# A decoder layer on one core: queries in two halves through self-attention, cross-attention and the feed-forward

## The chip, the cores and the metric

The kernel runs on one core of a Trainium2 chip. TensorE (PE), VectorE (DVE), ScalarE (ACT), GpSimd (POOL) and SyncE (SP) run their own instruction streams and meet at semaphores; SP, POOL and ACT also issue DMAs. The metric is the device time of one execution in microseconds, as a median over runs.

## The reference

One decoder layer in float32 with norms behind each block, on x of 1024 tokens by 128, with a context of 6404 tokens:

```python
def _L0_attn_ref(x, wq, bq, wk, bk, wv, bv, wo, bo):      # 16 heads of 8, causal
    scores = jnp.einsum('bhqd,bhkd->bhqk', q, k) * scale
    attn = jax.nn.softmax(scores + mask, axis=-1)
    out = jnp.einsum('bhqk,bhkd->bhqd', attn, v)
    return out.transpose(0, 2, 1, 3).reshape(b, t, d) @ wo + bo
...
def _L0_ffn_ref(x, Wg, W1, W2, W3, Ws1, Ws2, Ws3):        # 8 experts of 176, top 2, shared 352
    top_logits, idx = jax.lax.top_k(xf @ Wg, K)
    w = jnp.zeros((n, E), x.dtype).at[jnp.arange(n)[:, None], idx].add(jax.nn.softmax(top_logits))
    h = jax.nn.silu(jnp.einsum('tc,ech->eth', xf, W1)) * jnp.einsum('tc,ech->eth', xf, W2)
    y = jnp.einsum('eth,ehc,te->tc', h, W3, w)
    hs = jax.nn.silu(xf @ Ws1) * (xf @ Ws2)
    return y + hs @ Ws3
x = _layernorm(x + _L0_attn_ref(x, ...))
x = _layernorm(x + _L0_xattn_ref(x, ctx_1024, ctx_1024, mask, ...))   # the same, 6404 keys, a mask of columns
x = _layernorm(x + _L0_ffn_ref(x, ...))
```

## The kernel before

**Scores.** Queries and keys are split in three bf16 parts; six products of parts are stacked on 48 rows, with a row for a shift and, in cross-attention, three for the mask. A *step* is one tile of 128 keys against 512 queries of two heads (a *pair*, 8 in all): two matmuls into two PSUM banks, one exponential of 128 x 1024 by ACT (line 319) into a ring of six, and the value matmuls (line 289) with 9 columns a head, the ninth summing the weights. Score banks form three slots, so a score waits for the exponential three steps back. Values run four steps behind, two steps to a batch; a batch's four outputs lie in four 32-row quadrants of bank 6 or 7, by head and half of the queries. In self-attention the last four key tiles of a pair concern the second half of the queries only; on diagonal tiles DVE multiplies the ring by a triangle (line 347).

**Lent steps.** In cross-attention 64 of 816 steps get their exponential from DVE in eight instructions (lines 327 to 338). DVE also compares the mask's rows with the first (line 1115, 64 checks) and, under self-attention, splits the cross keys in bf16 parts (lines 1065 to 1070), which POOL stores in DRAM and SP loads again, stacked, pair by pair.

**Order.** All orders are written out by hand. For each pair all steps of both halves of the queries go through `scores_and_values`. Behind the last pair comes the tail: `normalise_heads`, `spread_pe`, `project_out`, `norm_dve`, `turn_pe`, and then either the queries of cross-attention with their bounds (`queries_pe`, `bounds_pe`, `shift_dve`, `ranges_dve`) or the router and the feed-forward. The feed-forward has 28 units of 128 hidden columns by 512 tokens: two hidden products, Silu on ACT, the gate and (22 units) the router weight on DVE, one product down. The weights are stored in DRAM and spread over partitions by SP.

## Time and profile before

| | |
|---|---|
| median of three runs | 990.33 us (990.13 to 991.21) |
| time of the profiled execution | 992.97 us |
| its span | 990.2 us |
| PE busy | 880.8 us, 89% |
| DVE busy | 816.6 us, 82% |
| ACT busy | 808.5 us, 82% |
| POOL busy | 80.1 us, 8% |

```profile
PE   6789945999999999999999999999999999937995
...
DVE  6679879788988899898889889888989888946455
ACT  3379913999999999999999999999999999902221
...
PEclk9989965999999999999999999999999999956999
```

Each digit is the busy share of a slice of 24.8 us in tenths; the last line is the granted TensorE clock. The two places where PE and ACT drop together, slices 6 and 7 and slice 36, lie behind self-attention and behind cross-attention; the feed-forward follows, where PE alone is full.

### The profile page before, as it was taken

The page shows a single profiled execution, that of the slowest core. Times are in us where ns is not written, and L with a number is a line of the kernel's source. Part 1 is how long each engine was busy: PE and PEld are TensorE (multiplying, and loading weights), DVE is VectorE, ACT ScalarE, POOL GpSimd, SP SyncE. Part 2 cuts the span into 40 slices and gives each one's busy share as a digit, 9 for nine tenths or more (in the row PEclk, how much of TensorE's full clock was granted, in tenths as well). Part 3 has the DMA queues.
Part 4 walks back from the last instruction along what each step waited for, and adds up shares of the span by engine and source line. Part 5 has one row for each costly group of instructions (what it writes and reads, how often), then busy time and mean ns, then how long its engine had stood idle before and what let it go on. Part 6 is the DMA issues. An engine that isn't in the chain of part 4 may idle for free.

```text
span 990.2 us, 15287 instructions
## 1 busy us (share of the span) xinstructions
PE 880.8 (89%) x5895; PEld 209.6 (21%) x5895; DVE 816.6 (82%) x1029; ACT 808.5 (82%) x890; POOL 80.1 (8%) x138
## 2 busy tenths in 40 slices
PE   6789945999999999999999999999999999937995
PEld 3512221111111111111111111111111111114442
DVE  6679879788988899898889889888989888946455
ACT  3379913999999999999999999999999999902221
POOL 4612100000000000000000000000000000000000
PEclk9989965999999999999999999999999999956999
DMA  7734424701211221121122113111311111131800
GB/s 246 117 99 127 140 88 102 202 33 51 82 40 34 65 74 51 48 80 44 34 60 96 34 37 91 45 34 47 109 34 34 40 48 34 34 115 31 205 0 21
DMA packets 24063, 71.98 MB, mean 73 GB/s; under 512 B 7676, under 2 KB 9868, under 8 KB 22692
## 3 DMA queue, kind: packets, MB, share of 16 engines
q0 software_dynamic: 9472, 43.93, 15.3%
q1 hardware_dynamic: 13316, 23.57, 8.8%
q10 hardware_dynamic: 1200, 3.48, 1.0%
q8 instruction: 47, 0.77, 0.3%
q14 instruction: 28, 0.23, 0.1%
HBM read 58.41 MB, written 11.38 MB: 70 GB/s over the span
## 4 chain that ended last, share of the span: by engine, by line
PE 46%; ACT 29%; issue 12%; DVE 5%; SPq 4%; DMA 3%; ACTq 0%; DVEq 0%
ACT ring L319 29%; PE ps L289 19%; PE ps L259 16%; PE ps L915 5%; PE ps L926 2%; SPq L367 1%; DVE dens L518 1%; PE ps L864 1%; SPq L376 1%; DMA b_v<-in_b_v 1%; DMA dens<-oev 1%; SPq L377 1%; PE ps L536 1%; PE ps L856 1%; SPq L728 0%
## 5 line engine op out<-in xcount | busy, mean ns | idle before, releaser
L319 ACT ACTIVATE ring<-ps 128x1024 f32<-128x1024 f32 (+1 forms) x832 | 767.1, 1042 | 35.0 <-PE ps L259 34.1
L289 PE MATMUL ps<-ring,vx_cross 128*9 128x512 f32 x3008 | 394.1, 596 | 0.5 <-ACT ring L319 0.5
L259 PE MATMUL ps<-region_q,region_k 52*128 52x512 bf16 x1632 | 293.0, 387 | 43.9 <-ACT ring L319 9.7
L259 PEld LDWEIGHTS ps<-region_q,region_k 52*128 52x128 bf16 x1632 | 69.3, 93 | 471.6 <-ACT ring L319 427.4
L337 DVE SCALAR_TENSOR_TENSOR lane<-lane,region_q 128x1024 f32<-128x1024 f32 x129 | 158.0, 1225 | 4.4
L327 DVE TENSOR_SCALAR region_q<-ps 128x1024 int32<-128x1024 f32 x64 | 78.4, 1224 | 61.7 <-PE ps L259 61.7
L337 DVE SCALAR_TENSOR_TENSOR bound_queries<-bound_queries,region_q 128x1024 f32<-128x1024 f32 x63 | 77.2, 1225 | 2.2
L289 PEld LDWEIGHTS ps<-ring,vx_cross 128*9 128x9 f32 x3008 | 44.8, 88 | 103.0 <-issue 80.7
L289 PE MATMUL ps<-ring,vx_self 128*9 128x512 f32 (+3 forms) x384 | 56.0, 504 | 5.1 <-issue 4.0
L995 ACT ACTIVATE ring<-ps 128x512 f32<-128x512 f32 (+1 forms) x28 | 16.6, 597 | 53.2 <-PE ps L915 53.2
L915 PE MATMUL ps<-xT,region_m 128*128 128x512 f32 (+1 forms) x112 | 55.5, 622 | 1.3 <-DVE wT L1184 1.3
L335 DVE SCALAR_TENSOR_TENSOR lane<-region_q 128x1024 f32<-128x1024 f32 x43 | 52.7, 1226 | 1.5
L338 DVE SCALAR_TENSOR_TENSOR lane<-lane,region_q 128x1024 f32<-128x1024 f32 x43 | 52.7, 1225 | 1.5
L331 DVE TENSOR_SCALAR region_q<-region_q 128x1024 int32<-128x1024 int32 x64 | 44.4, 694 | 2.2
L330 DVE TENSOR_SCALAR region_q<-region_q 128x1024 int32<-128x1024 int32 x64 | 44.4, 694 | 2.2
L825 POOL DMA_DIRECT2D kst_self<-in_mask x32 | 17.4, 544 | 347.1 <-DVE kst_self L1115 347.1
L825 POOL DMA_DIRECT2D yn<-in_mask x32 | 17.2, 538 | 291.3 <-DVE yn L1115 291.3
L1200 DVE TENSOR_TENSOR ring<-ps,ring 128x512 f32<-128x512 f32 x22 | 15.2, 691 | 24.5 <-ACT ring L995 24.5
L289 PE MATMUL ps<-lane,qp 128*9 128x512 f32 x172 | 33.1, 593 | 0.0
L568 ACT ACTIVATE rstd<-rstd 128x8 f32<-128x8 f32 x3 | 0.6, 208 | 39.5 <-DVE rstd L559 39.5
L1115 DVE SCALAR_TENSOR_TENSOR kst_self<-kst_self,region_m 128x801 f32<-128x801 f32 x32 | 31.6, 987 | 0.0
L1115 DVE SCALAR_TENSOR_TENSOR yn<-yn,region_m 128x801 f32<-128x801 f32 (+1 forms) x32 | 31.6, 986 | 0.0
(169 smaller groups left out, 559.5 us busy)
## 6 DMA issues: line engine op xcount, KB each, us to landing
kst_self<-in_mask POOLq DMA_DIRECT2D x32, 400.5 KB, 3.5
yn<-in_mask POOLq DMA_DIRECT2D x24, 400.5 KB, 3.5
kscr_cross<-region_k POOLq DMA_DIRECT2D x24, 204.0 KB, 3.3
region_k<-kscr_cross SPq DMA_DIRECT2D x16, 306.0 KB
kTscr<-region_m POOLq DMA_DIRECT2D x8, 408.0 KB, 4.6
region_k<-kscr_cross SPq DMA_DIRECT2D x16, 204.0 KB
region_m<-in_mask POOLq DMA_DIRECT2D x1, 3202.0 KB, 19.5
yn<-in_mask POOLq DMA_DIRECT2D x8, 398.5 KB, 5.7
```

The lines of the kernel that those rows point to most:

```text
L259: last = pe.matmul(ps[:, 2 * (k % SLOTS) + a, at:at + m], kst[n][rows, (p % 2) * pl.width + kt * P:(p % 2) * pl.width + (kt + 1) * P], qs[ ...
L289: ins = pe.matmul(ps[row:row + VW, 6 + p % 2, q0 - x * BANK:BANK], head, weights, start=piece == first if not pl.causal else kt == 0, stop ...
L319: act.activation(out, banks, ACT.Exp).then_inc(exped, 1)
L327: dve.tensor_scalar(bits, flat[:, 2 * (k % SLOTS) * BANK:(2 * (k % SLOTS) + 2) * BANK], TO_BITS, -128.0 * 2.0 ** 23, ALU.mult, ALU.max).th ...
L330: ch.link(dve.tensor_scalar(power, bits, 0x7F800000, 0x40000000, ALU.bitwise_and, ALU.bitwise_xor))
L331: ch.link(dve.tensor_scalar(bits, bits, 0x007FFFFF, 0x3F800000, ALU.bitwise_and, ALU.bitwise_or))
L335: ch.link(dve.scalar_tensor_tensor(out=out, in0=mantissa, scalar=SERIES[0], in1=mantissa, op0=ALU.add, op1=ALU.mult))
L337: ch.link(dve.scalar_tensor_tensor(out=out, in0=out, scalar=c, in1=mantissa, op0=ALU.add, op1=ALU.mult))
L338: dve.scalar_tensor_tensor(out=out, in0=out, scalar=SERIES[-1], in1=power.bitcast(F32), op0=ALU.add, op1=ALU.mult)\
L825: pool.dma_start(mchk[i % 2][:, 0:m], A["mask"][i // MCOLS * P:(i // MCOLS + 1) * P, c:c + m])\
L915: last = pe.matmul(ps[0:m, 2 * (i % 3) + k, :], wk[:, c:c + m], xT[:, x * BANK:(x + 1) * BANK], start=True, stop=True)
L1115: dve.scalar_tensor_tensor(out=piece, in0=piece, scalar=1.0, in1=row0[:, c:c + m], op0=ALU.mult, op1=ALU.is_equal, accum_out=good[:, GOOD[ ...
```

## The change

The 1024 queries are treated as two halves of 512. A *unit* is now a half and a pair (cross-attention, 16 units of 51 steps) or a half and two pairs (self-attention, 4 units of 6 steps and 4 of 14). A batch holds two steps of one half, either one key tile for two pairs (self) or two key tiles of one pair (cross, where the two partial sums are added later); its four quadrants are two heads by two steps. A plan places steps and batches in one sequence over all units, so ACT's ring does not start anew. The number of steps is as before; 60 are lent to DVE instead of 64, at positions given per unit.

The first half's tail of self-attention stands among the steps of the second half's last units (`first_half`), the second half's among the steps of the first cross unit (`second_half`), the first half's tail of cross-attention and its router among the steps of unit 8 (`first_outputs`), and the second half's among the feed-forward units of the first half. Bank 7 (`AUX`) serves these pieces. The spread now precedes the reciprocal, which is taken over 128 partitions in four pieces; the root of the norm is three Newton steps on DVE instead of ACT's Sqrt; the bias of the cross values is folded into the output bias; ACT evicts the cross values; all 16 key reductions stand ahead of self-attention. The self keys of all pairs are loaded at the start; cross keys are loaded once per unit, 16 times instead of 8. The feed-forward runs all units of the first half and then all of the second.

```diff
+EVENLY = (3, 16, 28, 41)
+SHARED_AT = {0: (5, 44), 1: (6, 18, 30, 42), 7: (2, 13, 24, 35), 8: (5, 49), 9: (9, 20, 31, 42), 15: (2, 13, 24, 35)}
+FIRST_TILES = 31
...
+        due = lambda b: min(b[-1] + (SHARED_LAG if b[-1] in self.lent_at else lag), self.n + lag)
+        self.order = sorted((due(b), i) for i, b in enumerate(self.batches))
...
+def self_units():
+    units = []
+    for x in range(HALVES):
+        for g in range(PAIRS // 2):
+            pieces = []
+            for kt in range(4 * x + 4):
+                q0 = max(x * BANK, kt * P)
+                if kt == 4 * x + 3:
+                    pieces[-1].append((kt, q0, (x + 1) * BANK - pieces[-1][0][1]))
+                else:
+                    pieces.append([(kt, q0, 0)])
+            units.append((x, 6 if x else 6 + g % 2, [(2 * g + c, s, False) for s in pieces for c in range(2)]))
+    return units
+
+
+def cross_units():
+    units = []
+    for u in range(HALVES * PAIRS):
+        at = SHARED_AT.get(u, EVENLY)
+        lent = list(SHARED_TILES)[:len(at)]
+        tiles = [kt for kt in range(NC_) if kt not in lent]
+        for pos, kt in zip(at, lent):
+            tiles.insert(pos, kt)
+        x, p = divmod(u, PAIRS)
+        units.append((x, 6 + u % 2, [(p, [(kt, x * BANK, 0)], kt in lent) for kt in tiles]))
+    return units
+
+
+SELF = Plan("self", self_units(), 4, True)
+CROSS = Plan("cross", cross_units(), 4, False)
+AUX = 7
 
 
...
-        UNITS = [(j, x) for x in range(HALVES) for j in FORDER if j >= NEXP] + \
-            [(j, x) for x in range(HALVES) for j in FORDER if j < NEXP]
+        UNITS = [(j, x) for x in range(HALVES) for j in FORDER]
         FIRST_HALF = UNITS.index((FORDER[-1], 0))
-
-        def queries_sp_self(sp):
+        weighed = lambda i: sum(j < NEXP for j, _ in UNITS[:i + 1])
...
 
-            sp.wait_ge(sem("wT_ready"), 1)
-            sp.dma_start(wscr[:, :], wT[:, :]).then_inc(sem("w_stored"), 16)
-            sp.wait_ge(sem("w_stored"), 16)
             for x in range(HALVES):
+                if x == 1:
+                    sp.wait_ge(sem("cross_wT"), 2)
+                    sp.dma_start(wscr[:, half(1)], wT[:, half(1)]).then_inc(sem("w_stored1"), 16)
+                    sp.wait_ge(sem("w_stored1"), 16)
                 for j, (c, m) in enumerate(FCH[:NEXP]):
                     r = 0
                     while r < m:
                         e = (c + r) // HE
                         k = min(m - r, (e + 1) * HE - c - r)
-                        sp.dma_start(wbc[j][r:r + k, x * BANK:(x + 1) * BANK], bass.AP(wscr, e * T + x * BANK, [[0, k], [1, BANK]]))\
+                        sp.dma_start(wbc[j][r:r + k, half(x)], bass.AP(wscr, e * T + x * BANK, [[0, k], [1, BANK]]))\
                             .then_inc(sem("w_spread_late") if x else sem(f"w_spread{j // SPREADS}"), 16)
                         r += k
-            sp.wait_ge(sem("ffn_normed"), QT)
...
+            def first_half(k):
+                k -= SELF.start[4]
+                if k == 8:
+                    pe.wait_ge(sem("ld_late"), 16 * 10)
+                    pe.wait_ge(sem("self_evicted"), 4)
+                    value_bias_pe(pe)
+                if k == 16:
+                    pe.wait_ge(sem("v_bias"), 2)
+                    spread_pe(pe, "self", 0)
+                if k == 23:
+                    project_out(pe, "self", 0, w["o1"], xT, AUX, 0)
+                if k == 30:
+                    turn_pe(pe, "self", 0, AUX, 0)
+                if k == 32:
+                    pe.wait_ge(sem("self_xT"), 1)
+                    queries_pe(pe, "cross", w["q2"], 0, AUX)
...
+            def second_half(k):
+                if k == 16:
+                    pe.wait_ge(sem("cross_ranged"), 2)
+                    spread_pe(pe, "self", 1)
+                if k == 23:
+                    project_out(pe, "self", 1, w["o1"], xT, AUX, 1)
+                if k == 31:
+                    turn_pe(pe, "self", 1, AUX, 1)
+                if k == 33:
+                    pe.wait_ge(sem("self_xT"), 2)
+                    queries_pe(pe, "cross", w["q2"], 1, AUX)
+                if k == 36:
+                    bounds_half_pe(pe, 1)
+
...
             for i in range(2, len(UNITS) + 2):
                 if i < len(UNITS):
                     hidden(i)
                 down(i - 2)
+                if i == 4:
+                    spread_pe(pe, "cross", 1)
...
                     pe.wait_ge(sem("gated"), i + 1)
                 else:
-                    pe.wait_ge(sem("activated"), i + 1 - 2 * (len(FCH) - NEXP))
+                    pe.wait_ge(sem("activated"), weighed(i))
+                if i in (0, FIRST_HALF + 1):
+                    pe.wait_ge(sem("cross_evicted"), HALVES * PAIRS + x - 1)
+                    pe.wait_ge(sem("cross_wT"), x + 1)
                 pe.matmul(ps[:, 6 + x, :], w3[0:m, j, :], hbuf(i)[0:m, :], start=j == FORDER[0],
                           stop=j == FORDER[-1]).then_inc(sem("down"), 1)
 
...
-            store_last(act, SELF)
-            norm_act(act, "self")
-            bounds_act(act, "cross")
-            exponentials(act, CROSS)
-            store_last(act, CROSS)
+            for i, (c, m) in enumerate(CH):
+                n = m // P
+                act.wait_ge(sem("ctx_v_projected"), i + 1)
+                act.activation(vx["cross"][:, :, 4 * i:4 * i + n, 0:HD].rearrange("p h t d -> p t h d"),
+                               ps[:, 2 + i % 2, 0:m].rearrange("p (t h d) -> p t h d", h=H, d=HD), ACT.Copy)\
+                    .then_inc(sem("cross_v_ready"), 1)
+
...
-            dve.wait_ge(sem("ld_kv2"), 64)
-            for i, (c, m) in enumerate(CH):
-                n = m // P
-                dve.wait_ge(sem("ctx_v_projected"), i + 1)
-                dve.tensor_tensor(vx["cross"][:, :, 4 * i:4 * i + n, 0:HD].rearrange("p h t d -> p t h d"),
-                                  by_head(ps[:, 2 + i % 2, 0:m]), rows(brow["v2"], n), ALU.add)\
-                    .then_inc(sem("cross_v_ready"), 1)
-
-            dve.wait_ge(sem("ld_late"), 16 * 10)
-            ch.link(dve.tensor_scalar(mku[:, :], mk[:, :], MASKED, None, ALU.mult))
-            split(dve, ch, mku[:, :], [mkp[:, i, :] for i in range(3)], mku[:, :], sem("mask_split"))
...
+                split_keys(3, i)
+            diagonals(4, 1)
+            add_value_bias(dve)
+            add_bias(dve, ch, "o1", 0)
+            diagonals(4, 2)
+            for i in range(2, 4):
+                split_keys(3, i)
+
+            for i in range(4):
+                reciprocal_dve(dve, ch, "self", 0, i)
+            evict(dve, SELF, 4)
+            heads_dve(dve, ch, "self", 0)
+            diagonals(5, 0)
+            norm_sums(dve, ch, "self", 0, AUX, 0)
+            diagonals(5, 1)
+            norm_scale(dve, ch, "self", 0, xn)
+            diagonals(5, 2)
+
+            turn_dve(dve, "self", 0, AUX, 0)
+            evict(dve, SELF, 5)
+            queries_half_dve(dve, ch, 0)
+            diagonals(6, 0)
+            shift_half_dve(dve, 0)
+            diagonals(6, 1)
+            ranges_dve(dve, ch, "cross", ps[:, AUX, :], half(0), GOOD["cross0"])
+            diagonals(6, 2)
+
+            for i in range(4):
+                split_keys(4, i)
+            evict(dve, SELF, 6)
+            for i in range(4):
+                split_keys(5, i)
+            diagonals(7, 0)
...
-
-        def norm_scale(dve, ch, n, dst):
-            for t in range(QT):
+        def norm_scale(dve, ch, n, x, dst):
+
+            cols = slice(tiles(x).start, tiles(x).stop)
+            for t in tiles(x):
                 last = dve.bn_aggr(mv[:, t, :], st[:, t, :])
             ch.link(last)
-            dve.tensor_scalar(rstd[:, :], mv[:, :, 1], EPS, None, ALU.add).then_inc(sem(n + "_var"), 1)
-            dve.wait_ge(sem(n + "_std"), 1)
-            ch.link(dve.reciprocal(rstd[:, :], rstd[:, :]))
-            for t in range(QT):
+            v, r, z = var[:, cols], rstd[:, cols], newton[:, cols]
+            ch.link(dve.tensor_scalar(v, mv[:, cols, 1], EPS, None, ALU.add))
+            ch.link(dve.tensor_scalar(r.bitcast(I32), v.bitcast(I32), -0.5, float(0x5F3759DF), ALU.mult, ALU.add))
+            for _ in range(3):
+                ch.link(dve.tensor_tensor(z, r, r, ALU.mult))
+                ch.link(dve.scalar_tensor_tensor(out=z, in0=z, scalar=-0.5, in1=v, op0=ALU.mult, op1=ALU.mult))
+                ch.link(dve.scalar_tensor_tensor(out=r, in0=z, scalar=1.5, in1=r, op0=ALU.add, op1=ALU.mult))
+            for t in tiles(x):
                 dve.tensor_scalar(dst[:, t, :], yn[:, t, :], mv[:, t, 0:1], rstd[:, t:t + 1], ALU.subtract, ALU.mult)\
                     .then_inc(sem(n + "_normed"), 1)
...
+                if 3 <= i < 7:
+                    reciprocal_dve(dve, ch, "cross", 1, i - 3)
+                if i == 7:
+                    heads_dve(dve, ch, "cross", 1)
+                if i == 8:
+                    norm_sums(dve, ch, "cross", 1, AUX, 1)
+                if i == 9:
+                    norm_scale(dve, ch, "cross", 1, xn)
+                if i == 10:
+                    turn_dve(dve, "cross", 1, AUX, 1)
+                if i == 12:
+                    route_dve(dve, ch, "cross", 1, AUX, 1)
+                if i == 14:
+                    turn_weights_dve(dve, "cross", 1, AUX, 1)
```

Three places in the order of instructions follow. The first is PE behind self-attention; w_q is the query weight, w_o the output weight, hsel the matrix that spreads a head's sum. Before:

```order
L289 MATMUL ps<-ring,vx_self 9x256 x2
L289 MATMUL ps<-ring,vx_self 9x128 x2
L528 MATMUL ps<-dens,hsel 128x512 x2
L536 MATMUL ps<-w_o,ring 128x128 x8
L574 MATMUL ps<-ident,xn 128x128 x8
L420 MATMUL ps<-xT,w_q 128x512 x2
L432 MATMUL ps<-bound_queries,bound_kpos 96x512
L432 MATMUL ps<-bound_queries,bound_kneg 96x512
...
L259 MATMUL ps<-region_q,region_k 128x512 x12
L289 MATMUL ps<-ring,vx_cross 9x512 x4
```

After, the same pieces for the first half, in the middle of self-attention (two stretches):

```order
L578 MATMUL ps<-dens,hsel 128x512
L284 MATMUL ps<-region_q 128x512 x4
...
L284 MATMUL ps<-region_q 128x512 x2
L594 MATMUL ps<-w_o,xT 128x128 x4
L284 MATMUL ps<-region_q 128x512 x2
...
L313 MATMUL ps<-ring,vx_self 9x384 x4
L625 MATMUL ps<-ident,xn 128x128 x4
L284 MATMUL ps<-region_q 128x512 x4
...
L434 MATMUL ps<-xT,w_q 128x512
L284 MATMUL ps<-region_q 128x512 x4
```

Spread, projection, turn and queries stood in one block; each now covers one half and has steps of the other half in between.

The second is DVE in the same place. Before, the tail is one block behind the last eviction:

```order
L356 COPY oev<-ps 128x512
...
L518 RECIPROCAL dens<-dens 16x512 x2
L522 TENSOR_TENSOR ring<-xT,ps 128x512 x2
L543 TENSOR_TENSOR yn<-ps,xn 128x512
...
L557 BN_AGGR mv<-st 128x2 x8
L559 TENSOR_SCALAR rstd<-mv 128x8
L561 RECIPROCAL rstd<-rstd 128x8
L563 TENSOR_SCALAR xn<-yn,mv,rstd 128x128 x8
L581 COPY xT<-ps 128x512 x2
```

After, it stands among masks (ring<-ring,keep), evictions (oev<-ps) and key splitting (region_k):

```order
L1311 TENSOR_TENSOR region_k<-region_k 128x816
L584 RECIPROCAL yn<-ps 128x128 x4
L378 COPY oev<-ps 128x512
L589 TENSOR_TENSOR xT<-xT,yn 128x512
L368 TENSOR_TENSOR ring<-ring,keep 128x4x128
L599 TENSOR_TENSOR yn<-ps,xn 128x512
...
L617 SCALAR_TENSOR_TENSOR rstd<-newton,rstd 128x4
L619 TENSOR_SCALAR xn<-yn,mv,rstd 128x128 x4
L368 TENSOR_TENSOR ring<-ring,keep 128x8x128
L630 COPY xT<-ps 128x512
L378 COPY oev<-ps 128x512
```

In between, in the part left out, stand the sums, one more mask and the Newton steps.

The third is PE at the start of the feed-forward, where L915 and L926, now L1151 and L1165, are the hidden and the down products. Before:

```order
L536 MATMUL ps<-w_o,ring 128x128 x8
L574 MATMUL ps<-ident,xn 128x128 x8
L902 MATMUL ps<-wg,xT 128x8 x8
L915 MATMUL ps<-xT,region_m 128x512 x4
L941 MATMUL ps<-ident,sel 8x128 x8
L915 MATMUL ps<-xT,region_m 96x512 x2
L926 MATMUL ps<-ring,region_m 128x512
```

After:

```order
L578 MATMUL ps<-dens,hsel 128x512
L1151 MATMUL ps<-xT,region_m 128x512 x2
...
L594 MATMUL ps<-w_o,xT 128x128 x4
...
L625 MATMUL ps<-ident,xn 128x128 x4
L1151 MATMUL ps<-xT,region_m 128x512 x2
L1165 MATMUL ps<-ring,region_m 128x512
L653 MATMUL ps<-wg,xT 128x8 x4
...
L689 MATMUL ps<-ident,sel 8x128 x4
```

The projection, turn and router of the second half moved behind the first units; the transposed router weights, once ahead of the third unit, come after the fifteenth.

## Rows read from the trace of the kernel before

**Rows 1.** Windows by stage: us, busy us of each engine (instructions), PEclk, DMA share, GB/s
```profile
55.00:129.00 74.00, 71.16 (x554) 16.70 (x550) 62.62 (x115) 64.86 (x74) 17.33 (x32) 0.99 0.42 132
129.00:166.00 37.00, 15.43 (x40) 7.89 (x42) 30.75 (x67) 4.78 (x5) 0.00 (x0) 0.59 0.26 82
...
217.00:304.20 87.20, 82.65 (x618) 14.89 (x620) 77.70 (x82) 87.11 (x95) 4.30 (x8) 1.00 0.18 54
...
867.00:906.00 39.00, 18.74 (x56) 11.63 (x53) 20.91 (x48) 2.79 (x4) 1.45 (x3) 0.53 0.21 73
906.00:987.00 81.00, 72.90 (x179) 31.85 (x177) 43.94 (x85) 19.62 (x32) 0.00 (x0) 0.98 0.29 72
```

**Rows 2.** Timeline of the start and between the attentions: start us, us, engine, line
```profile
31.14 1.91 DVE L1039 TENSOR_REDUCE extc<-region_m 128x1 f32<-128x816 f32 x2
...
132.61 6.55 DVE L518 RECIPROCAL dens<-dens 16x512 f32<-16x512 f32 x2 [0.59 <-DMA dens<-oev]
...
141.22 3.78 PE L536 MATMUL ps<-w_o,ring 128*128 128x128 f32 x16
...
147.86 0.20 DVE L561 RECIPROCAL rstd<-rstd 128x8 f32<-128x8 f32 x1 [0.27 <-ACT rstd L568]
...
165.43 1.46 PE L259 MATMUL ps<-region_q,region_k 52*128 52x512 bf16 x6 [6.80 <-DMA region_q<-sscr_cross]
```

**Rows 3.** Timeline of the end of cross-attention and the feed-forward
```profile
867.17 0.69 DVE L356 COPY oev<-ps 128x512 f32<-128x512 f32 x1 [0.94 <-PE ps L289]
...
872.50 1.28 ACT L568 ACT_TABLE_LOAD   x1 [7.35 <-issue]
...
887.41 3.78 PE L536 MATMUL ps<-w_o,ring 128*128 128x128 f32 x16 [2.20 <-issue]
...
906.26 1.28 ACT L995 ACT_TABLE_LOAD   x1
...
907.56 1.09 ACT L995 ACTIVATE ring<-ps 128x512 f32<-128x512 f32 x2
...
911.69 0.35 SPq L775 DMA_DIRECT2D region_q<-wscr  x1
...
974.83 1.88 PE L915 MATMUL ps<-xT,region_m 128*128 128x512 f32 x4
...
986.61 0.41 SPq L779 DMA_DIRECT2D out<-yn  x1
```

**Rows 4.** The page's costliest groups, whole program: busy us, mean ns, idle before
```profile
L319 ACT ACTIVATE ring<-ps 128x1024 f32<-128x1024 f32 (+1 forms) x832 | 767.1, 1042 | 35.0 <-PE ps L259 34.1
...
L327 DVE TENSOR_SCALAR region_q<-ps 128x1024 int32<-128x1024 f32 x64 | 78.4, 1224 | 61.7 <-PE ps L259 61.7
...
L338 DVE SCALAR_TENSOR_TENSOR lane<-lane,region_q 128x1024 f32<-128x1024 f32 x43 | 52.7, 1225 | 1.5
...
L330 DVE TENSOR_SCALAR region_q<-region_q 128x1024 int32<-128x1024 int32 x64 | 44.4, 694 | 2.2
...
L1115 DVE SCALAR_TENSOR_TENSOR kst_self<-kst_self,region_m 128x801 f32<-128x801 f32 x32 | 31.6, 987 | 0.0
```

**Rows 5.** Groups by shape in self-attention, 45 to 129 us, DVE
```profile
L347 DVE TENSOR_TENSOR ring<-ring,keep 128x256 f32<-128x256 f32 x64 | 24.4, 421 | 2.0 <-ACT ring L319 1.2
...
L1070 DVE TENSOR_TENSOR region_k<-region_k 128x816 bf16<-128x816 f32 x8 | 8.1, 1008 | 0.3
L1067 DVE TENSOR_TENSOR region_k<-region_m,region_k 128x816 f32<-128x816 f32 x8 | 8.0, 1001 | 0.0
...
L356 DVE COPY oev<-ps 128x512 f32<-128x512 f32 x8 | 5.5, 692 | 9.1 <-PE ps L289 9.1
...
L1069 DVE CAST region_k<-region_k 128x816 bf16<-128x816 f32 x8 | 4.6, 577 | 0.0
```

**Rows 6.** The page's DMA issues, KB each and us to landing
```profile
kscr_cross<-region_k POOLq DMA_DIRECT2D x24, 204.0 KB, 3.3
```

**Rows 7.** Windows in the feed-forward, columns as in rows 1
```profile
915.00:920.00 5.00, 5.00 (x13) 2.09 (x12) 1.38 (x2) 1.04 (x3) 0.00 (x0) 1.00 0.99 250
935.00:940.00 5.00, 5.00 (x13) 2.19 (x12) 2.76 (x4) 1.19 (x2) 0.00 (x0) 1.00 0.13 38
```

1131 lines of the change are left out of this document (655 added, 476 removed).

## Prediction

> **What bounds the kernel now.** I read the table of windows first, cut at the stages [rows 1]. Four things stand in it. Self-attention (55 to 129 us) keeps TensorE (PE) busy for 71 of 74 us. Then comes a gap of 37 us with PE busy for 15.4 and ScalarE (ACT) for 4.8: the norm and the projections between the attentions. In cross-attention, one pair of heads takes 87.2 us with ACT busy for 87.1, PE for 82.7 and VectorE (DVE) for 77.7. A second gap of 39 us precedes the feed-forward, which takes 81 us with PE busy for 72.9. So cross-attention is bound by ACT's exponentials, with DVE a little below, and the two gaps (76 us) are bound by no engine: they are a chain of short steps. The timeline shows its long links: two reciprocals of 16 partitions in 6.55 us, the projection at 141.22, the square root's reciprocal at 147.86, and the first cross scores only at 165.43 [rows 2]. The second gap runs from the last eviction at 867.17 [rows 3].
>
> The costliest groups [rows 4] give the steady price. ACT does 94 exponentials of a pair in 87.2 us, 0.928 us each. The exponential that DVE takes over ("lent") is 1.22 + 2 x 0.69 + 5 x 1.225 = 8.73 us, 8.8 with its gaps, and a mask check 0.99 + 0.08 = 1.07.
>
> **The change, part by part.** It leaves the work almost alone and moves the gaps beside other work. I follow the time stage by stage.
>
> *Start.* The 13 evictions of the cross values go from DVE to ACT. Before, DVE first finished two reductions (from 31.14, 1.91 us) [rows 2]; ACT is free then. I expect self scores some 1.4 us earlier, near 43.7. All 16 reductions now stand ahead of self-attention on DVE: 31.1 + 16 x 0.955 = 46.4.
>
> *Self-attention.* ACT needs 48 exponentials of 1024 columns and 32 of 768, as before: about 48 x 0.92 + 32 x 0.70 = 67 us. The single-tile values that filled only two quadrants are gone, since a batch is now one key tile for two pairs, so PE falls below ACT. But DVE now has this work from 46.4 on [rows 5]: key splitting 8 x (0.58 + 1.00 + 0.58 + 1.01, with gaps 3.3) = 26.4; masks, which go from 64 of 256 columns to 16 of 512 (about 0.69, as any 512-column instruction there) and 8 of 1024 (1.23): 20.9; evictions 8 x 0.69 = 5.5; mask row, bound keys and value bias 3.3; a bias 0.7; and the first half's tail. That tail: reciprocals 3.3 (half of 6.55, since the length of a row counts and not the partitions, now in four pieces), heads 0.7, sums 1.6, norm 4.0 (the eleven chained small steps of the Newton root at 0.24, the spacing around the row of 0.20 at 147.86, plus 1.4), turn 0.7, queries with relu and split 3.5, shift and ranges 3.1, in all 16.9 with rounding. Sum 73.7: DVE, not ACT, ends this stage, at 120.2 without waits. For handshakes (late loads, DVE waiting for PE's projection, turn and queries, an eviction due before bank 6 may be reopened, key stores that must land) I add 6 us, bounds 2 and 14: nothing in the trace shows them. The last mask lies 4 us before the last eviction, one value batch follows it, and then PE issues cross scores: 123.5. The first 31 key tiles are stored and loaded by GpSimd's queue after the fifth split (3.3 us landing [rows 6], six loads of about 0.6 us issue and as long to land), close to 125, and the eviction of the last self unit must be done by the fifth cross step. I take **126** for the start of cross-attention, against 165.4 before: 39.4 us gained.
>
> *Cross-attention.* 816 steps as before, but 60 are lent instead of 64, so ACT has 756 exponentials instead of 752: 4 x 0.93 = +3.7. The stage took 867.1 - 165.4 = 701.7, so 705.4. Beside it now lie on PE two tails of about 4 us each (one spread, four projections, four turns, queries, bounds, router). A normal half-unit of 51 steps holds 47 exponentials (43.6 us) against PE's 82.7 / 2 = 41.3; units 0 and 8 hold 49 (45.5) and have slack for it. I charge 2 us for the lumps. On DVE a lent step plus one check is 9.9 us, with an eviction 10.6. Lent steps 12 or 13 apart leave 10.2 or 11.1 us, which is enough. In units 7 and 9 they are 11 apart (9.3 us): three intervals want 31.4 including one double check and have 27.8. What exceeds a tolerance of 1 to 1.5 us (a score slot that is not read in time stops PE's next score) is lost: 2 us each, 4 in all. Bounds: 0, and 2 us in each of 13 checked units, 26. Keys are loaded 16 times instead of 8, at a DMA share of 0.18 now: hidden. Sum **711**, end at 837.
>
> *Cross tail and feed-forward.* Before, the span ends 990.2 - 867.1 = 123.1 us after the last values. After, counted from there (E): ACT evicts nothing but issues four stores, as it did before, and its next table load then stood at 872.50, 5.4 us after E; with the load of 1.28 the first Silu starts at E + 6.8. PE passes its branch in about 2.2 us (the wait ahead of 887.41) and has three hidden units by E + 7.4, so it waits about 1 us. A unit is 2.58 us (six passes at 974.83 and the like: three pairs of 0.86). The second half's tail adds 4.5 us on PE. DVE's first reciprocal stands before unit 3 and waits for PE's spread after `down(2)`; PE's `hidden(5)` waits for unit 3's gate: 1.7 us, and the heads 0.9. The largest term is new: the second half's router weights are stored after unit 14 and spread by 18 DMAs, all of which unit 17 waits for. A half is 1408 rows of 2 KB, 2.9 MB; the spreads began at 911.69 [rows 3] and ran at about 250 GB/s until they were through before 938 [rows 7], 11.6 us a half. The weights are ready to store 0.8 us after unit 15 starts, the store takes 1.8, the first spread 1.5 to move data: all land at 15.7, and PE wants the product at 12.5: 4.1 us with the multiply. One smaller stall at unit 22, 0.7. Counting units gives the last hidden pair at E + 83 and the end 15.4 us later less 0.5 (974.83 to 990.2; half the output is stored early): **E + 97.8**, 25.3 us gained.
>
> The Exp of the second router stands between Silu 11 and Silu 12. In the rows a table load is 1.28 us and the first Silu starts 0.02 us behind it (906.26, 907.56) [rows 3]: two switches and the Exp are 2.8 us, which PE's lead of two units covers. The Trainium skill (ScalarE: Activation LUTs, What ACT_TABLE_LOAD costs) puts a switch at 2.66 us with a drain. By that rule the detour is 5.6 us and PE would wait about 2 us more, a sum of 937. I go by the row.
>
> *Sum.* 126 + 711 + 97.8 = 935 as span, against 990.2. The profiled execution took 992.97, 2.8 above its span; the median of the runs shown is 990.33. So 55 us less is 938 in that execution's own time, and **935 us** against the median.
>
> **Rivals.**
> (a) *The tails hide only in part.* DVE comes late from a tail to the next lent step and PE, in order, waits at each hand-over: for, DVE already holds 77.7 of 87.2 us; against, units 0 and 8 hold two lent steps instead of four, which frees 17.6 us for a tail of 17 to 22. If a third of the 37 us of the first gap comes back, +12, and backlog costs 26 instead of 4, then 935 + 12 + 22 = 969; with only one of them 947 to 957.
> (b) *Fewer waits than charged.* Handshakes 2 instead of 6, no backlog, weights early since nothing else uses the DMAs: 935 - 4 - 5 - 4 = 922.
> (c) *The clock falls in self-attention.* DVE-bound, PE idles in pieces. In the two gaps the granted clock was 0.59 and 0.53 [rows 1] (between 1.2 and 2.4 GHz), after stretches in which PE was idle for several us. At 1.2 GHz the values of a batch take 1.9 instead of 1.05 us; over half the self stage, 20 of 40 batches x 0.85 = 17 us, most beside DVE: +8, 943. It lies inside the range.
> (d) *Slower than before: the key loads.* Each half-unit now needs the whole key stack of the next pair within 43.6 us instead of 87.2, behind stores in SP's queue. If a load took 47.3 us, every one of 15 units would lose 3.7, and the gain of 55 would be gone; from there on it is slower: at 48.2 us 15 x 4.6 = 69 are lost, 1004. Against: a pair window moves at 54 GB/s on a share of 0.18, with masks and keys together.
> (e) *The order isn't overlapped at all*, since the new pieces wait on their own previous piece at once. The orders shown speak against it: seven and more steps stand between them. Then only PE's better filled self stage is gained: about 980.
>
> **How the numbers follow.** The forecast 0.66, with its own range 925 to 948; (a) 0.15; (b) 0.11; (c) is within the forecast's; (e) 0.04; (d) 0.04. The range takes (b) and the lower part of (a): 919 to 957. A run tells 0.2% (2 us) from no change. Faster by more 0.95, within 0.01, slower 0.04.
>
> **What would show it.** Right: DVE over 90% busy from 46 to 120 us with ACT idle in pieces; first cross scores between 122 and 130; no PE gap over 5 us between the attentions; 756 exponentials in 705 to 715 us; the granted clock near 1.00 in both former gaps; a PE wait of some 4 us on a weight multiply about 45 us into the feed-forward. Wrong: cross scores after 135 (handshakes undersized), a pair of half-units over 90 us (backlog), PE waiting for DMAs of keys, or a tail above 103 us.

## The result: 964.45 us, and where the time went

The changed kernel takes 964.45 us (median of 4 runs, 958.43 to 969.02) against 990.65 for the kernel before (median of 4). The ratio is 0.972, with an interval of 0.969 to 0.976: 26 us faster where the forecast said 55. It lies outside the range (919 to 957). The execution profiled here is the slowest of the four, 969.02 us with a span of 967.2, so its own terms add up to some 4 to 5 us more than the median. Its last part is long too: from the last cross values to the end it is 105.2 us, where the nine other profiles of kernels with this feed-forward have 99.4 to 102.8.

The profile cuts at the same three places as the sum of the prediction (E is the end of the last cross values, 861.96):

| | forecast | measured | off by |
|---|---|---|---|
| first cross scores | 126 | 145.34 | +19.3 |
| cross-attention, to E | 711 | 716.6 | +5.6 |
| from E to the end of the span | 97.8 | 105.2 | +7.4 |
| span | 935 | 967.2 | +32 |

The windows of the changed kernel (us; busy us of PE, PEld, DVE, ACT and POOL; granted clock of TensorE; DMA share; GB/s), the self stage in pieces, one pair of half-units and the start of the feed-forward:

```profile
44.00:57.00 13.00, 5.33 (x32) 0.86 (x32) 5.09 (x7) 5.48 (x7) 0.00 (x0) 0.55 0.78 129
57.00:82.00 25.00, 21.93 (x234) 5.78 (x230) 21.64 (x42) 23.98 (x30) 6.51 (x12) 0.96 0.39 114
82.00:100.00 18.00, 11.76 (x68) 2.24 (x66) 10.50 (x14) 9.02 (x11) 2.15 (x4) 0.62 0.33 108
...
47.00:145.30 98.30, 71.92 (x584) 16.74 (x584) 66.05 (x119) 65.61 (x77) 16.57 (x30) 0.81 0.40 103
...
145.30:160.00 14.70, 10.96 (x54) 1.70 (x58) 11.48 (x14) 9.09 (x10) 6.43 (x11) 0.57 0.52 165
...
220.00:307.00 87.00, 82.11 (x612) 14.92 (x612) 81.37 (x89) 86.90 (x95) 5.37 (x10) 1.00 0.29 83
```

Cross-attention is what it was in [rows 1]: 87 us for a pair of half-units with ACT full. The row from 47 to 145.3 is the surprise. DVE, which I took for the bound, is busy 66 of 98 us; no engine is full. In [rows 1] PE had 71 of 74 us in that stage. What they wait for stands in the timeline of PE (start, duration, in brackets the idle time before it and what ended it):

```profile
55.57 1.03 PE L284 MATMUL ps<-region_q 49*128 49x512 bf16 x4 [6.32 <-DMA region_q<-sscr_self]
...
88.94 1.19 PE L578 MATMUL ps<-dens,hsel 48*128 48x512 f32 x1 [4.03 <-DMA xT<-oev]
...
126.60 1.07 PE L313 MATMUL ps<-ring,vx_self 128*9 128x256 f32 x16 [2.34 <-ACT ring L341]
...
130.53 1.90 PE L313 MATMUL ps<-ring,vx_self 128*9 128x512 f32 x8 [1.89 <-DVE oev L378]
...
145.34 1.46 PE L284 MATMUL ps<-region_q,region_k 52*128 52x512 bf16 x6 [1.49 <-DMA region_k<-kscr_cross]
...
152.21 1.90 PE L313 MATMUL ps<-ring,vx_cross 128*9 128x512 f32 x8 [2.63 <-DVE oev L378]
```

The first is the load of the self queries of pairs 2 to 7. The second is the spread of the first half, which waits for the stores of unit 3. After each of them matmuls take about twice as long (1.03 for what is 0.61 at full clock); ahead of the first the clock had fallen already, to 0.50 from 46 us on. The third is put down to ACT, but it ends with DVE's mask (125.23 to 126.46), which stands behind the four range steps. DVE, in order, idles with them and then makes PE wait in its turn:

```profile
58.25 0.69 DVE L368 TENSOR_TENSOR ring<-ring,keep 128x512 f32<-128x512 f32 x1 [7.71 <-ACT ring L341]
...
91.09 3.93 DVE L584 RECIPROCAL yn<-ps 128x128 f32<-128x128 f32 x4 [3.56 <-PE ps L578]
...
103.14 0.69 DVE L368 TENSOR_TENSOR ring<-ring,keep 128x512 f32<-128x512 f32 x1 [6.80 <-ACT ring L341]
...
148.14 0.58 DVE L1305 CAST region_k<-region_m 128x816 bf16<-128x816 f32 x1 [5.28 <-DMA kscr_cross<-region_k]
```

The last is split 7, which waits until piece 5 is stored; eviction 7 stands behind it, and PE's first cross values wait for that (152.21 above). In the feed-forward the same reading gives three places: the first hidden products at 865, at the lower clock, the heads' product at 891, and the late router weights at 931, with slow matmuls behind the last two:

```profile
865.05 8.45 PE L1151 MATMUL ps<-xT,region_m 128*128 128x512 f32 x12 [3.08 <-issue]
...
891.35 1.79 PE L594 MATMUL ps<-w_o,xT 128*128 128x128 f32 x8 [2.01 <-DVE xT L589]
892.93 2.96 PE L1151 MATMUL ps<-xT,region_m 128*128 128x512 f32 x4
...
931.10 2.08 PE L1165 MATMUL ps<-ring,region_m 128*128 128x512 f32 x2 [4.67 <-DVE ring L1519]
932.97 3.42 PE L1151 MATMUL ps<-xT,region_m 128*128 128x512 f32 x4
```

### The profile page after: what moved, and what is told of

Read it like the earlier page. It is cut to its first block, busy times and chain, and to the rows that moved or that the text cites. A ratio compares the mean times of both kernels' runs of the same rounds, so it can differ in the third digit from the quotient of the medians.

```text
span 967.2 us, 15470 instructions
## 1 busy us (share of the span) xinstructions
PE 864.7 (89%) x5897; PEld 201.1 (21%) x5897; DVE 792.9 (82%) x1047; ACT 813.2 (84%) x900; POOL 87.4 (9%) x150
## 4 chain that ended last, share of the span: by engine, by line
PE 42%; ACT 25%; issue 10%; DVE 9%; DMA 7%; SPq 3%; POOL 2%; ACTq 0%; DVEq 0%; POOLq 0%
ACT ring L341 25%; PE ps L313 18%; PE ps L284 15%; PE ps L1151 4%; DMA region_q<-sscr_self 2%; DMA kscr_cross<-region_k 2%; PE ps L1165 2%; DMA region_k<-kscr_cross 2%; DVE lane L357 2%; SPq L416 1%; SPq L417 1%; DVE region_q L348 1%; SPq L925 1%; POOL region_q L550 1%; PE ps L434 1%
## 5 line engine op out<-in xcount | busy, mean ns | idle before, releaser
L284 PE MATMUL ps<-region_q,region_k 52*128 52x512 bf16 x1632 | 292.3, 387 | 43.5 <-ACT ring L341 14.2
L357 DVE SCALAR_TENSOR_TENSOR lane<-lane,region_q 128x1024 f32<-128x1024 f32 x120 | 147.0, 1225 | 4.1
L348 DVE TENSOR_SCALAR region_q<-ps 128x1024 int32<-128x1024 f32 x60 | 73.4, 1223 | 31.8 <-PE ps L284 31.6
L357 DVE SCALAR_TENSOR_TENSOR bound_queries<-bound_queries,region_q 128x1024 f32<-128x1024 f32 x60 | 73.5, 1225 | 2.1
L1151 PE MATMUL ps<-xT,region_m 128*128 128x512 f32 (+1 forms) x112 | 58.3, 650 | 3.1 <-issue 3.1
L313 PE MATMUL ps<-ring,vx_self 128*9 128x512 f32 (+3 forms) x384 | 44.1, 550 | 12.2 <-DVE ring L368 6.3
L355 DVE SCALAR_TENSOR_TENSOR lane<-region_q 128x1024 f32<-128x1024 f32 x40 | 49.0, 1226 | 1.4
L358 DVE SCALAR_TENSOR_TENSOR lane<-lane,region_q 128x1024 f32<-128x1024 f32 x40 | 49.0, 1225 | 1.4
L352 DVE TENSOR_SCALAR region_q<-region_q 128x1024 int32<-128x1024 int32 x60 | 41.7, 694 | 2.0
L351 DVE TENSOR_SCALAR region_q<-region_q 128x1024 int32<-128x1024 int32 x60 | 41.6, 694 | 2.1
L368 DVE TENSOR_TENSOR ring<-ring,keep 128x512 f32<-128x512 f32 (+1 forms) x24 | 20.7, 868 | 23.6 <-ACT ring L341 23.1
L1165 PE MATMUL ps<-ring,region_m 128*128 128x512 f32 (+1 forms) x56 | 29.7, 615 | 5.7 <-DVE ring L1519 5.7
```

The source lines that it names most:

```text
L284: last = pe.matmul(ps[:, 2 * (k % SLOTS) + a, at:at + m], key_stack(n, step.unit, step.pair, rows, kt), qs[rows, step.pair, q0:q0 + m], st ...
L313: ins = pe.matmul(ps[row:row + VW, pl.banks[step.unit], q0 - step.x * BANK:BANK], held, weights, start=kt == 0 if pl.causal else k == firs ...
L348: dve.tensor_scalar(bits, flat[:, 2 * (k % SLOTS) * BANK:(2 * (k % SLOTS) + 2) * BANK], TO_BITS, -128.0 * 2.0 ** 23, ALU.mult, ALU.max).th ...
L351: ch.link(dve.tensor_scalar(power, bits, 0x7F800000, 0x40000000, ALU.bitwise_and, ALU.bitwise_xor))
L352: ch.link(dve.tensor_scalar(bits, bits, 0x007FFFFF, 0x3F800000, ALU.bitwise_and, ALU.bitwise_or))
L355: ch.link(dve.scalar_tensor_tensor(out=out, in0=mantissa, scalar=SERIES[0], in1=mantissa, op0=ALU.add, op1=ALU.mult))
```

## The experiments

Theory A: in-order engines that wait for DMAs and for one another set the self stage. Its rival is my forecast's own: DVE's sum of work does. Each time is the median of 5 or 6 runs. Ratios are to the kernel before on the same chip; that of the changed kernel is 0.972. "Cross scores" is the first cross matmul in the profile. In the changed kernel's first profile, against which I count, self scores started at 43.79 us, in most others at 42.1 to 42.7, so of what comes "sooner" below, 1 to 1.7 us mostly isn't the edit's.

**e_dve: the work of the supposed bound taken away.**

```diff
-    ch.link(dve.tensor_tensor(kp_tmp, src, parts[0], ALU.subtract))
-    ch.link(dve.tensor_copy(parts[1], kp_tmp))
-    dve.tensor_tensor(parts[2], kp_tmp, parts[1], ALU.subtract)
```

> Edit, part of the computation left out: of each of the eight key pieces VectorE only rounds to the first part (0.58 us) and that part is stored three times; the two subtractions and the second rounding are not done (8 x (1.00 + 0.58 + 1.01) = 20.7 us less on VectorE, all within self-attention and the start of cross-attention). Theory of my prediction (VectorE's sum of work bounds self-attention): the cross scores, at 145.3 in the changed kernel, start 20 us sooner, at 125, and the time is 943 to 945 us. Theory A (in-order waits on DMAs and on each other set the stage; VectorE is busy only 68 of the 98 us from 47 to 145): the wait of 6 to 8 us for the queries and of 4 us for the stores ahead of the spread stay, with the slow clock behind them; what goes are the mask waits of 0.5 to 0.9, eviction 6 behind split 4 and the late key pieces: cross scores at 136 to 139, 954 to 958 us.

The kernel leaves out the two subtractions and the second rounding of each key piece and stores the first part three times, so it does not compute the layer. Measured: 966.88 us (0.976, 0.973 to 0.979), cross scores at 145.32. The windows of e_dve, same columns:

```profile
47.00:145.30 98.30, 71.89 (x580) 17.01 (x572) 49.01 (x104) 64.49 (x76) 16.40 (x30) 0.81 0.40 104
```

DVE has 17 us less to do in this stretch (66.05 to 49.01), and the stage is not shorter by a tenth of a microsecond. So DVE's sum does not bound it. Theory A expected 6 to 9 us, which did not come either: the scores waited 4.73 us for keys, so PE was ready at 140.6 instead of 143.9, and the keys hid these 3 us. Behind the waits stood another chain; e_all and e_keys come to it.

**e_queries and e_queries2: the late landing of the self queries.** The two lines are added in two places:

```diff
+            sp.wait_ge(sem("self_q_loaded1"), 16 * QLOADS)   # ahead of the keys of pairs 6, 7
+            pool.wait_ge(sem("self_q_loaded1"), 16 * QLOADS) # ahead of the ten late loads
```

> Edit: GpSimd's ten late loads (0.9 MB, input rows, weights, biases) and the keys of pairs 6 and 7 (14 of SP's loads) are issued only once the queries of pairs 2 to 7 have landed. Changed kernel as measured: those queries take 20 us to land (55.3), TensorE waits 6.3 us at 55.57, ScalarE 7.3, VectorE 7.7, and the clock is 0.55 from 44 to 57 us. Theory A (contention: 3.9 MB move from 24 to 56 us at 121 GB/s): without 1.3 MB in the way they land at 45 to 49, the wait is 0 to 2 us, and the cross scores, at 145.3 now, start at 138 to 140: 957 to 959 us. Rival B (the small transfers are slow by themselves): the wait stays 6 to 8 us, 964 us. Rival C (VectorE bounds self-attention, as I predicted): the wait goes but TensorE waits as much for masks later, cross scores at 143 to 145, 963 us.

Measured: 965.94 us (0.975, 0.972 to 0.977), no gain. The wait at the queries fell from 6.32 to 2.32 us (49.42), as A said, but the edit made a new one. The timelines of e_queries, DVE and then PE:

```profile
59.01 0.19 DVE L1325 TENSOR_SCALAR mku<-mk 128x51 f32<-128x51 f32 x1 [5.72 <-DMA tri<-in_c_tri]
```

```profile
61.61 1.47 PE L313 MATMUL ps<-ring,vx_self 128*9 128x384 f32 x8 [6.10 <-DVE ring L368]
```

PE waited 6.10 us for the mask that stands behind this step of DVE. e_queries2 leaves the one small load that this step needs (`mk`) ahead and holds back the other nine.

> Edit: as e_queries, but the row of the mask that VectorE splits early (26 KB) keeps its place ahead, so only the other nine late loads and the keys of pairs 6 and 7 wait for the queries. e_queries brought the queries' landing from 55.5 to 49.4 us and TensorE's wait from 6.3 to 2.3, but VectorE then waited 5.7 us for the late loads, and TensorE 6.1 us for the mask behind them (61.61). Theory A (that wait was a new one, made by my edit): it goes, cross scores start 5 to 6 us sooner than 145.3 (139 to 140), 959 us. Rival C (the stage has other limits behind it): TensorE's next waits, at the spread and the evictions, grow by as much; 143 to 145, 963 us.

Measured: 961.11 us (0.968, 0.966 to 0.970), cross scores at 140.62, 4.7 us sooner (3.6 counted from the first self scores); the wait for the queries is 2.88 us. A had expected 5 to 6 us and 959. That e_queries gained nothing shows how a moved load turns up somewhere else.

**e_stores and e_stores2: the stores ahead of the spread.** In the changed kernel SP's queue issues them nearly back to back (first and last of the 32):

```profile
61.38 0.61 SPq L416 DMA_DIRECT2D dens<-oev  x1
...
86.80 0.67 SPq L417 DMA_DIRECT2D xT<-oev  x1
```

```diff
-            store_unit(sp, SELF, u)
+            store_unit(sp, SELF, u, (0,))      # u = 0 to 3
+            store_unit(pool, SELF, u, (1,))    # GpSimd's queue takes the other four
```

> Edit: of the 8 stores of each of the first four self units, GpSimd's queue issues 4 and SP's 4, instead of SP's all 8. Changed kernel as measured: SP issues them back to back from 61.4 to 87.5 us (0.65 us each), the spread matmul waits 4.03 us for the last (88.94), TensorE then runs at half clock until 100.2, VectorE idles 3.56 and 6.80 us. Theory A (SP's queue bounds the spread): the last store is issued by 81.5 and landed by 84, before TensorE comes to the spread at 84.9; no wait, clock 1.00 from 82 to 100, cross scores 7 to 10 us sooner (136 to 138), 955 to 958 us. Rival B (VectorE bounds self-attention): TensorE meets VectorE's masks and splits instead and gains 2 us or less, 962 to 964 us.

Measured: 963.03 us (0.972, 0.969 to 0.974). The spread ran at 84.12 without a wait, as expected, but the row of e_stores after it is

```profile
91.64 1.89 PE L313 MATMUL ps<-ring,vx_self 128*9 128x512 f32 x8 [4.61 <-DVE oev L380]
```

Eviction 4 stood behind four reciprocals. Cross scores came at 142.9, 2.5 us sooner instead of 7 to 10, and the time is that of the changed kernel within its interval. e_stores2 changes that order too:

```diff
-            for i in range(4): reciprocal_dve(dve, ch, "self", 0, i)
-            evict(dve, SELF, 4)
+            reciprocal_dve(dve, ch, "self", 0, 0)
+            evict(dve, SELF, 4)
+            for i in range(1, 4): reciprocal_dve(dve, ch, "self", 0, i)
```

> Edit: as e_stores, and VectorE evicts self unit 4 after the first of the four reciprocals instead of after all four. In e_stores the wait of the spread for the stores (4.03 us) was gone, but TensorE waited 4.61 us at 91.64 for eviction 4, behind 4 us of reciprocals, and fell to the lower clock there; cross scores at 142.9, 963.0 us. Theory A (one in-order wait took the place of the other): no wait above 1.5 us from 80 to 104, clock 1.00 there, cross scores at 138 to 140, 958 us. Rival B: VectorE has no slack left there, TensorE waits for the masks of unit 5, and cross scores stay at 142 to 143, 963 us.

Measured: 957.26 us (0.966, 0.964 to 0.969), cross scores 10.3 us sooner, with the query wait (5.94) still in it:

```profile
135.08 1.38 PE L284 MATMUL ps<-region_q,region_k 52*128 52x512 bf16 x6 [0.56 <-DMA region_k<-kscr_cross]
```

Counted from the first self scores (42.24) it is 8.7 us. So the spread's wait was worth 9 us in the profile and 6 to 7 in the median: the 4 us themselves, eviction 4, and the half-speed stretch behind.

The Trainium skill (DMA: Bandwidth & Descriptors, Issuing engines are not separate DMA queues) says that issuing from several engines saves only issue time, which is usually small beside the DMA. For this series of small stores the issue was the long part: 0.52 to 0.79 us for most stores of 2 or 16 KB, 5.3 us for a unit's eight, while PE could start 1.5 us after the last had been issued (87.47 to 88.94). The wait went when the issue was divided.

**e_order: only DVE's order near the end of the stage.**

```diff
-    ranges_dve(...); diagonals(6, 2); split_keys(4); evict(dve, SELF, 6)
+    diagonals(6, 2); ranges_dve(...); evict(dve, SELF, 6); split_keys(4)
-    split_keys(7); evict(dve, SELF, 7)
+    evict(dve, SELF, 7); split_keys(7)
```

> Edit, VectorE's order alone: the evictions of self units 6 and 7 stand ahead of splitting key pieces 4 and 7 instead of behind them, and the mask of (6, 2) ahead of the four range steps. Changed kernel as measured: TensorE waits 2.34 us at 126.60 (mask behind the ranges), 1.89 at 130.53 (eviction 6 behind split 4), then runs at half clock until 134, and 2.63 at 152.21 (eviction 7 behind split 7, which itself waits 5.28 us for a store). Theory A (in order, VectorE makes TensorE wait for what stands behind an instruction that nobody needs yet): the three waits go; first cross scores 4 to 5 us sooner (141) unless the keys' landing holds them, first cross values at 146 instead of 152.2; 959 us. Rival B (VectorE's sum bounds): the waits move to the next mask or split, 963 to 965 us.

Measured: 964.7 us (0.972, 0.969 to 0.974), no gain. The waits of 2.34 us (mask) and 2.63 us (eviction 7) are gone; eviction 6, now behind the range steps, still costs 1.92. But the timeline of PE has what was saved in front of the keys:

```profile
146.60 1.46 PE L284 MATMUL ps<-region_q,region_k 52*128 52x512 bf16 x6 [3.17 <-DMA region_k<-kscr_cross]
...
176.64 0.39 PE L284 MATMUL ps<-region_q,region_k 52*128 52x512 bf16 x2 [2.31 <-DMA region_k<-kscr_cross]
```

**e_kfirst: the first keys from SP's queue instead of GpSimd's.**

```diff
-    load_keys(pool, 0, 0, FIRST_TILES * P, "cross_k_first")   # between the stores of pieces 4 and 5
+    load_keys(sp, 0, 0, FIRST_TILES * P, "cross_k_first")     # behind the stores of unit 6
```

The same run also evicts unit 7 ahead of split 7.

> Edit: the first 31 key tiles of cross-attention are loaded from SP's queue instead of GpSimd's, where they stood between the stores of pieces 4 and 5, and VectorE evicts self unit 7 ahead of splitting piece 7. Changed kernel as measured: GpSimd waits 3.60 us for piece 4 to land and issues six loads until 139.45, piece 5's store follows, VectorE waits 5.28 us for it (148.14) ahead of split 7, evicts unit 7 at 151.46, and TensorE waits for that 2.63 us at 152.21; ScalarE has 5.6 us idle between 145.3 and 160. Theory A: with eviction at about 144 and piece 5 stored about 3.5 us earlier, TensorE's first cross values follow by 148 and ScalarE is busy from 145.5 on; first scores stay at 145, the time falls by 4 to 5 us, 960 us. Rival B (the keys of tiles 32 on, which need split 7, then are the next wait): gain 2 us or less, a wait at tile 31 of several us.

Measured: 968.51 us (0.977, 0.975 to 0.980), if anything slower than the changed kernel, which neither theory said. The two queues' rows, of e_kfirst first:

```profile
138.34 3.79 SPq L399 DMA_DIRECT2D region_k<-kscr_cross  x6
...
156.03 1.46 PE L284 MATMUL ps<-region_q,region_k 52*128 52x512 bf16 x6 [9.13 <-DMA region_k<-kscr_cross]
```

and of the changed kernel:

```profile
136.63 2.85 POOL L399 DMA_DIRECT2D region_k<-kscr_cross  x5 [0.31 <-issue]
```

The same six loads were waited for until 13.9 us after the last was issued on SP's queue (142.1 to 156.0), and until 5.9 us after on GpSimd's (139.5 to 145.3). The Trainium skill (DMA: Bandwidth & Descriptors, Issuing engine by pattern) calls SP's and ScalarE's path generally the faster one; in this place the measurement is the other way, and it decides. Why is not settled: the loads also stood beside other stores than before, piece 5's among them, and no run moved the loads alone.

**e_fill: does the low clock behind a wait cost anything by itself?**

```diff
+    for i in range(16):   # ahead of the wait for the self queries; results unread
+        pe.matmul(ps[:, 7, :], kst["self"][0:49, 0:P], qs[0:49, 0, 0:BANK], start=True, stop=True)
```

> Edit: ahead of its wait for the queries of pairs 2 to 7 TensorE does 16 matmuls of 512 columns more into bank 7, whose results nobody reads (6.9 us at the lower clock), so that it idles about 0 to 2 us there instead of 6.3. Nothing else changes. Theory A (the waits cost more than their length since the lower clock follows them; in the changed kernel it is 0.50 from 46 to 58.8 us): the clock is at 1.00 by 56 us, the work after it is done 2 us sooner, cross scores at 143, 962 us. Rival B (VectorE and ScalarE set the pace after the wait, so TensorE's clock there costs nothing): clock at 1.00, but cross scores at 145, 964 to 965 us.

Measured: 965.13 us (0.973, 0.971 to 0.976), cross scores at 144.46. It doesn't tell the theories apart, since the filler did not do what it was for. Windows of e_fill:

```profile
47.00:50.00 3.00, 3.00 (x15) 0.54 (x12) 2.68 (x4) 1.83 (x3) 0.00 (x0) 0.50 1.01 152
50.00:53.00 3.00, 3.00 (x9) 1.05 (x8) 0.39 (x1) 0.00 (x0) 0.00 (x0) 0.50 0.71 97
53.00:56.00 3.00, 3.00 (x11) 1.09 (x9) 0.00 (x0) 0.00 (x0) 0.00 (x0) 0.50 0.52 137
56.00:60.00 4.00, 4.00 (x39) 0.91 (x36) 1.39 (x4) 3.12 (x4) 0.00 (x0) 0.65 0.17 47
```

PE was busy throughout, and its clock was still 0.50 up to 56 us and 0.65 from 56 to 60, as in the changed kernel with its idle 6 us. In both it had been at 0.50 since 46 us, ahead of the wait and the filler (from 49.03 on). What a wait's slow clock costs alone stays open.

**e_weights: the late router weights by groups.**

```diff
-    if x == 1 and j == FORDER[len(FCH) - NEXP]:
-        dve.wait_ge(sem("w_spread_late"), 16 * sum(map(segments, range(NEXP))))
+    if j % SPREADS == 0:      # for both halves
+        dve.wait_ge(sem(f"w_late{j // SPREADS}"), ...)
```

> Edit: in the feed-forward the second half's router weights are waited for in three groups of six tiles (as the first half's are) instead of all 18 loads at once. Changed kernel as measured: 964.5 us (958 to 969), 105.2 us from the last cross values to the end; VectorE waits 8.15 us for the last weight load (930.35), TensorE 4.67 us at 931.10, and its next six matmuls run at the lower clock (2.08 + 3.42 us instead of 1.02 + 1.88, +2.6). Theory A (the wait is for all where the first group would do): the first six tiles are issued within 3 us and land by 923, ahead of TensorE's need at 925.4; both the wait and the slow matmuls go: end 7 us after the last values sooner, about 98, and 957 to 958 us. Rival B (the transfers themselves are late): the wait only moves to later groups, end at 102 to 105, 961 to 965 us.

Measured: 956.6 us (0.966, 0.964 to 0.968). From E to the end it takes 95.7 us instead of 105.2 (102.4 in the changed kernel's second profile). Not all of that is the edit's: the first twelve hidden matmuls, ahead of it, took 5.39 us instead of 8.45 (7.08 in the second). DVE's wait is down from 8.15 to 3.64 us, and PE's from 4.67 to 0.15:

```profile
919.84 0.69 DVE L1517 TENSOR_TENSOR ring<-ring,region_q 128x512 f32<-128x512 f32 x1 [3.64 <-DMA region_q<-wscr]
...
920.59 1.12 PE L1165 MATMUL ps<-ring,region_m 128*128 128x512 f32 x2 [0.15 <-DVE ring L1517]
```

Theory A holds; it expected 957 to 958 us.

**e_all, e_best and e_all_dve: all of it together.** e_all is e_weights, e_queries2, e_stores2, eviction 7 ahead of split 7, and eviction 6 and splits 4 and 5 ahead of the range steps. e_best also has, in the feed-forward,

```diff
-                if i == 7: heads_dve(dve, ch, "cross", 1)
+                if i == 6: heads_dve(dve, ch, "cross", 1)
```

> Edit: e_weights, e_queries2 and e_stores2 together, eviction 7 ahead of split 7, and around unit 6 VectorE does mask (6, 2), the rounding of piece 4, eviction 6, the rest of splits 4 and 5 and then the range steps. Measured apart: weights -8 us, queries -3 to -5 (cross scores 140.6), stores -7 to -10 (135.1), order alone 0 (the keys of the first 31 tiles landed late: 3.17 us wait at 146.6, 2.31 at 176.6). Theory A (each is a wait of its own and they follow one another): cross scores at 145.3 - 4.7 - 10.2 - 3 (order, now that the splits come sooner) = 127 to 128, last values to end 98, 964.5 - 18 - 8 = 936 to 940 us. Rival B (behind them stands one chain, split, store, landing, load of the keys on GpSimd's queue, so that the gains don't add): cross scores at 132 to 135 after a wait for keys of 2 to 6 us, 944 to 948 us.

> Edit: e_all, and in the feed-forward VectorE does the two steps of the heads' product ahead of gating unit 6 instead of unit 7. In the changed kernel TensorE waits 2.01 us for them at 891.35. Theory A: the wait falls to 0.7 or less and no other comes: 1.3 us less than e_all in the time from the last cross values to the end. Rival B: the gates of units 6 and 7 come late in turn (1.4 us), TensorE waits there: no difference.

> Edit: e_all with the key splits left out as in e_dve (20.7 us less work on VectorE; part of the computation is not done). It asks what bounds self-attention once the waits are gone. If VectorE does (my prediction's 73.7 us of work from 46.4 to 120), the cross scores start 10 to 20 us sooner than in e_all. If ScalarE does (67 us of exponentials from 42 to 44 on, so 111 at the earliest) or the remaining waits, they start 0 to 8 us sooner.

The first cross scores of e_all and, below, of e_all_dve:

```profile
132.46 1.46 PE L284 MATMUL ps<-region_q,region_k 52*128 52x512 bf16 x6 [3.14 <-DMA region_k<-kscr_cross]
```

```profile
128.79 1.46 PE L284 MATMUL ps<-region_q,region_k 52*128 52x512 bf16 x6 [6.24 <-DMA region_k<-kscr_cross]
```

Measured: e_all 945.51 us (0.953, 0.950 to 0.955), cross scores at 132.46 after a wait of 3.14 us for keys: rival B, within its numbers. e_best 943.78 (0.951, 0.949 to 0.953): PE's wait for the heads fell from 2.01 to 0.68 us (876.51) and no other came; the difference of 1.7 us lies within the intervals. e_all_dve 943.68 (0.952, 0.949 to 0.954): cross scores at 128.79, 3.7 us sooner, after a wait of 6.24 us for the same keys. So with the waits mended DVE's work matters for some 4 us of the start, not for the 10 to 20 of my theory. The keys are what the start waits for: PE itself was ready for the scores 6.8 us sooner than in e_all (122.55 against 129.32). The two medians differ by less than their intervals.

**e_keys: the keys of the first unit in three parts.**

```diff
-    if p == 4:  load_keys(pool, 0, 0, 31 * P, "cross_k_first")
+    if p == 3:  load_keys(pool, 0, 0, 25 * P, "cross_k_first")
+    if p == 5:  load_keys(pool, 0, 25 * P, 38 * P, "cross_k_next")
```

> Edit: e_best, and the keys of the first cross unit are loaded in three parts instead of two: tiles 0 to 24 once pieces 0 to 3 are stored (they are by 95 us), tiles 25 to 37 after piece 5, the rest after piece 7. In e_all and e_best the first cross scores waited 3.14 and 3.08 us for the keys of tiles 0 to 30, which needed piece 4, and tile 31 2.54 and 2.94 us for the rest. Theory B (the chain of the keys on GpSimd's queue sets the start): the first wait goes, cross scores at 129 to 130 (three us sooner), tile 25 follows 23 us later without a wait above 1 us, and tile 38 without one: 938 to 940 us, against 943.8. Rival C (the pieces 4 to 7 are no sooner, the wait only moves to tile 25 or 38): a wait of 3 to 6 us there, 943 us.

Measured: 937.38 us (0.945, 0.943 to 0.948), the fastest kernel here. The timeline of PE:

```profile
127.28 1.49 PE L313 MATMUL ps<-ring,vx_self 128*9 128x256 f32 x16 [1.33 <-DVE ring L368]
...
128.70 1.46 PE L284 MATMUL ps<-region_q,region_k 52*128 52x512 bf16 x6
```

The first cross scores follow the last self values with no wait for keys, and neither tile 25 nor 38 waits; one of 1.33 us is left at the keys of the second unit (176.85). So the chain of the keys (split, store, landing, load) was a limit of its own, worth the 3.08 us that e_best's scores waited for it. Of the 5.3 us by which they come sooner than in e_best (134.02) the rest is another: the query wait, which the edit does not touch, was 1.11 us in this profile and 3.96 in that of e_best.

**e_final: half the self queries first.**

```diff
-    load_queries(sp, "self", lo, hi, slice(0, T), ...)
+    load_queries(sp, "self", lo, hi, slice(0, BANK), ...)          # columns of the first half
+    load_queries(sp, "self", 0, PAIRS, slice(BANK, T), ...)        # the rest once these have landed
```

> Edit: e_keys, and the self queries of the first half (columns 0 to 511) are loaded ahead of those of the second, which wait with the late loads until the first have landed. TensorE waited 3 to 4 us for the queries of pairs 2 to 7 in e_all and e_best. Theory A (bytes): with half of them in the way the wait is 0 to 1 us and everything after it starts 3 us sooner; 936 to 938 us, 3 less than e_keys. Rival (what takes the time is each load's own way, not the bytes): the wait stays 3 to 4 us, no gain; or the second half's loads, twice as many on GpSimd's queue, come too late for unit 4 at 74 us and a new wait stands there.

Measured: 939.52 us (0.948, 0.946 to 0.950), not faster than e_keys. The wait for the queries is gone, as A expected (but it was only 1.11 us in e_keys' profile), and new ones stand at 64.84 on DVE and 66.27 on PE. The timelines of e_final, DVE and PE:

```profile
64.84 0.69 DVE L380 COPY oev<-ps 128x512 f32<-128x512 f32 x1 [3.70 <-DMA xT<-oev]
```

```profile
66.27 0.83 PE L313 MATMUL ps<-ring,vx_self 128*9 128x384 f32 x8 [3.53 <-DVE ring L368]
```

An eviction waits for the stores of the one two units before, here unit 0. They were not issued late: GpSimd's queue had issued its four of them by 58.50 us, in e_keys by 61.11, where the same eviction (64.17) did not wait. So DVE waited until 6.3 us after the last of them was issued, behind the second half's loads on the same queue. What held them there no run tried.

**after_again: the changed kernel's own scatter.**

> The changed kernel once more, with nothing edited, for its scatter: its first four runs were 958.4 to 969.0 us, those of the kernel before 990.1 to 991.2. If the late landing of the self queries scatters it, its median is 962 to 967 again and the first cross scores move with the length of that wait (8 us in the first profile); e_final, without the wait, should scatter less (under 4 us).

Measured: 965.87 us (0.971, 0.968 to 0.975; 958.14 to 967.76 in 6 runs), cross scores at 144.15 with a query wait of 7.53. e_final ranges over 3.6 us, e_keys over 7.4, the changed kernel over 9.6. But e_weights, which has the query wait too (6.55 us), ranged over 3.8. So the scatter isn't tied to that wait by these runs.

## Why the prediction was wrong, step by step

- **Start: right in number, in part by luck.** Self scores came at 43.79 in the first profile and 42.37 in the second; 43.7 was forecast. With the evictions on ACT they came 2.7 us sooner than before in the second profile (45.12 to 42.37), not 1.4, and in the first a wait of 1.76 us for their queries, which I had not counted, took half of that back.
- **DVE's work in self-attention: the sum was nearly right, its use was wrong.** Of the 73.7 us, 4.0 (split 7, eviction 7) fell behind the cross scores; 69.7 stand against 66.05 measured from 47 us on. But "DVE ends this stage" fell with e_dve: 17 us less work there moved the first cross scores by nothing.
- **Handshakes, 6 us with bounds 2 and 14: the step that failed.** DVE idled 98.3 - 66.05 = 32 us there. I said that nothing in the trace shows them and then bounded them narrowly. Three were to be had from numbers I held. I took the loads as there when asked for, though all self keys now load at the start beside the queries. I did not count the 32 stores ahead of the first spread on SP's queue; at 0.65 us each they are 21 us, and with what stands between them on that queue 26. And the change puts the spread's four reciprocals ahead of an eviction, and I did not ask who waits for it. With the three mended, and evictions 6 and 7 moved ahead (e_all), the first cross scores came at 132.5 instead of 145.3. The forecast's own list of signs names this miss: "cross scores after 135 (handshakes undersized)".
- **The key chain, "close to 125": wrong in size.** With the keys in the changed kernel's order they arrived at 145.3, and at 132.5 with the other waits mended. From the end of split 4 on I had counted a landing of 3.3 us, 3.6 of issue and as long to land, 10.5 in all; it took 15.7 (129.66 to 145.34), and 16.9 in e_all (115.61 to 132.46). For the later pieces I had not counted that a store waits for the landing of the piece before it and that the loads stand in between on one queue: that held split 7 until 148.14, and with it the eviction that I had said must be done by the fifth cross step.
- **Cross-attention: the terms right, its start missed.** ACT's exponentials are 756 x 0.9286 = 702.0 us, forecast 701.6. The packed units 7 and 9 cost 0.3 and 1.7 us of ACT's idle time, 2 each forecast. What was missed is the start: from 145.3 to 160 ACT is busy 9.09 of 14.7 us, 5.6 us lost to eviction 7 and the slow clock. That is as much as the difference of the term.
- **Cross tail and feed-forward: right place, wrong size.** ACT's first Silu came at E + 7.1 (6.8 forecast). The late weights stalled PE at the unit I named, by 4.67 us against 4.1, but matmuls at half clock behind it added 2.6 (2.08 + 3.42 instead of 1.02 + 1.88). The spreads were issued from 916.16 on, and all had landed by 930.35: 14.2 us where 13.1 were forecast (1.5 and 11.6); their issue was through at 925.1, 5 us sooner. The heads cost 2.01 (0.9 forecast) with 1.7 more of slow matmuls, and the first hidden matmul came 3.08 us after E, not 2.2, at the lower clock: the first twelve took 8.45 us, where e_weights has 5.39 (7.08 in the changed kernel's second profile, so part of this is scatter). Against these stand two that came out smaller, 0.6 us at the spread (1.7 forecast) and nothing at unit 22 (0.7).
- **The table switches.** The rows of the changed kernel are

```profile
904.71 1.28 ACT L684 ACT_TABLE_LOAD   x1
906.83 0.23 ACT L684 ACTIVATE lgs<-lgs 128x32 f32<-128x32 f32 x1 [0.84 <-DVE lgs L665]
907.08 1.28 ACT L1246 ACT_TABLE_LOAD   x1
908.37 0.60 ACT L1246 ACTIVATE ring<-ps 128x512 f32<-128x512 f32 x1
```

  Load, Exp, load and Silu stand within 0.02 us of one another but for a wait for DVE, and PE has no idle time there. So the row that I went by holds. By the Trainium skill (ScalarE: Activation LUTs, What ACT_TABLE_LOAD costs) a drain of 1.38 us would stand beside each load; none shows.
- **The rivals.** (c), the clock, happened: 0.55, 0.62 and 0.57 in three stretches in which PE idled, which my list of what would show it ("near 1.00 in both former gaps") denied. I had it as a price inside my own range instead of as the companion of every undercounted wait. (a) is nearest by its time (947 to 969), but by another mechanism: there was no backlog in cross-attention. (b), (d) and (e) did not occur. The key loads of the later units, which (d) was about, made nobody wait in the changed kernel.

e_keys, at 937 us, shows that most of the missing 29 us were waits that this order of the work put in, not work. Its span of 934.6 us meets the forecast's 935, but not term by term: it divides into 128.7, 713.5 and 92.4 where 126, 711 and 97.8 were forecast, so the last term made good what the first two missed.

## What to carry to other kernels

When a chain of small steps is laid beside other work on in-order engines, list for each step what it waits for, what stands behind it on its own engine, and how long its queue needs to issue what it depends on; price that instead of allowing a lump for handshakes. A wait that goes may only uncover the next (e_queries, e_order and e_final each took one away and gained nothing), so read the stage again after each. Before calling an engine the bound, ask whether the stage leaves it idle, or take work off it and see.

## What I had not expected of the hardware

- A store of 2 or 16 KB mostly holds SP's queue for 0.52 to 0.79 us, so the last of 32 begun at 61.4 us was issued at 87.5, and the spread waited 4.03 us for it.
- The same six key loads were waited for 13.9 us from SP's queue and 5.9 us from GpSimd's, counted from the last issue, with other traffic beside them.
- TensorE's granted clock stayed at 0.50 up to 56 us although it was kept busy from 47 us on, with filler matmuls from 49 to 56.
